# A casting DMA in place of ScalarE's rounding of x, and four slots for x's two parts

## The edit

From group 4 on, x_hi isn't written by ScalarE from the loaded x; a DMA on GpSimd's queue reads x from memory and writes it as fp32r. GpSimd issues the cast for group g+2 ahead of the addition for group g, and waits before it for TensorE's last step of group g-2, whose slot it fills. x_hi and x_lo have four slots instead of three. The loads of x into x_in stay, as the scores and the addition still read them.

```diff
-    ADJ, GR, PW, PH, WR, XR = 8, 10, 2, 3, 3, 4
+    ADJ, GR, PW, PH, WR, XR = 8, 10, 2, 3, 4, 4
...
+    CAST = 4
...
+        x_hi_cast = [sem(f"x_hi_cast{i}") for i in range(WR)]
...
             for g in range(ADDED, NG):
+                if g + 2 >= CAST and g + 2 < NG:
+
+                    if g + 2 > WR:
+                        pool.wait_ge(multiplied, c.last_step_of(g + 2 - WR) + 1)
+                    pool.dma_start(x_hi[:, (g + 2) % WR, :, 0:c.F], x_g[g + 2]).then_inc(x_hi_cast[(g + 2) % WR], 16)
                 pool.wait_ge(x_neg_ready, g - ADDED + 1)
+                wait_for_x(pool, g)
                 pool.dma_start(x_lo[:, g % WR, split(g), :], x_split(g), accum_op=ALU.add).then_inc(
                     x_lo_added[g % WR], 16)
...
             def high_x(g):
+                if g >= CAST:
+                    return
                 wait_for_x(act, g)
...
             def negated_x(g):
-                act.wait_ge(x_hi_ready, g)
+                if g < CAST:
+                    act.wait_ge(x_hi_ready, g)
+                else:
+                    act.wait_ge(x_hi_cast[g % WR], 16 * ((g - CAST) // WR + 1))
                 nc.scalar.mul(x_lo[:, g % WR], x_hi_read[:, g % WR, :, 0:c.F], -1.0).then_inc(x_neg_ready, 1)
```

## What the kernel has to compute

```python
def gnn(X, A, W, r):                      # X 8192x256, A 8192x8192 int32
    Wh = X @ W.T
    s_i, s_j = Wh @ r[:256, 0], Wh @ r[256:, 0]
    e = s_i[:, None] + s_j[None, :]
    e = jnp.where(e >= 0, e, 0.2 * e)
    e = jnp.where(A == 0, -jnp.inf, e)
    return jax.nn.gelu(jax.nn.softmax(e, axis=1) @ Wh, approximate=False)

out = layernorm(x + gnn(x, adj, W, r))
```

## The kernel as it stood

| | before |
|---|---|
| median of 3 runs (range) | 215.05 us (214.51 to 215.74) |
| the profiled execution: its time, its slowest core's span | 214.94 us, 213.1 us |
| PE busy | 202.7 us, 95% |
| DVE busy | 192.3 us, 90% |
| ACT busy | 177.8 us, 83% |
| POOL busy | 17.4 us, 8% |
| DMA moved | 51.17 MB |
| hardware queue q1; GpSimd's queue q0 (share of 16 engines) | 57.3%; 17.4% |
| the chain that ended last: PE, DMA | 78%, 13% |

### Its profile

The page is one execution under the profiler, slowest core; times in us unless marked ns, Lnnn a source line. Parts: engine busy times, 40 slices in busy tenths (PEclk is TensorE's granted clock), DMA queues, the critical chain, the costliest instruction groups (busy, mean ns, idle before and its releaser), DMA issues.

```text
span 213.1 us, 4242 instructions; the slowest of 8 cores (211.6 to 213.1 us)
## 1 busy us (share of the span) xinstructions
PE 202.7 (95%) x1602; PEld 198.0 (93%) x1602; DVE 192.3 (90%) x344; ACT 177.8 (83%) x224; POOL 17.4 (8%) x34
## 2 busy tenths in 40 slices
PE   8899998999999999999999999999999999999960
PEld 7688987999999999999999999999999999999940
DVE  0878989999999999999999999999999999975780
ACT  2789989999999998989898989999999965183471
POOL 2000101010101010101010101001010100000140
PEclk9999999999999999999999999999999999999996
DMA  5999999999999999999999997999840500000212
GB/s 159 303 318 321 306 316 343 316 380 302 337 337 372 298 378 307 385 290 371 290 348 290 301 314 252 312 364 303 272 86 17 98 3 0 0 5 2 75 51 82
DMA packets 10952, 51.17 MB, mean 240 GB/s; under 512 B 1200, under 2 KB 2480, under 8 KB 6960
## 3 DMA queue, kind: packets, MB, share of 16 engines
q1 hardware_dynamic: 8912, 43.52, 57.3%
q0 software_dynamic: 2016, 7.34, 17.4%
HBM read 42.47 MB, written 1.05 MB: 204 GB/s over the span
## 4 chain that ended last, share of the span: by engine, by line
PE 78%; DMA 13%; ACT 2%; DVE 2%; issue 1%; SPq 1%; POOL 0%; POOLq 0%; ACTq 0%
PE acc L842 25%; PE acc L835 25%; PE acc L836 25%; DMA adj_in<-adjT 13%; ACT gates L514 1%; PE acc L191 1%; SPq L435 1%; PE acc L202 1%; PE acc L203 1%; PE acc L204 1%; ACT P_hi L552 1%; DVE stats L234 0%; SPq L452 0%; DVE y L252 0%; DVE y L228 0%
## 5 line engine op out<-in xcount | busy, mean ns | idle before, releaser
L835 PE MATMUL acc<-x_hi,P_hi 128*128 128x258 f32 x480 | 116.3, 283 | 0.9 <-ACT P_hi L552 0.9
L836 PE MATMUL acc<-x_lo,P_hi 128*128 128x256 f32 x480 | 115.9, 282 | 0.0
L835 PEld LDWEIGHTS acc<-x_hi,P_hi 128*128 128x128 f32 x480 | 90.6, 189 | 1.1 <-issue 1.1
L836 PEld LDWEIGHTS acc<-x_lo,P_hi 128*128 128x128 f32 x480 | 90.5, 189 | 0.0
L693 DVE SCALAR_TENSOR_TENSOR weights<-R_row,X,gates 128x1024 f32<-128x1024 f32 (+1 forms) x72 | 78.3, 1127 | 3.3 <-ACT gates L514 1.2
L708 DVE SCALAR_TENSOR_TENSOR P_lo<-weights,V,P_hi 128x1024 fp32r<-128x1024 f32 (+1 forms) x68 | 75.2, 1147 | 0.5 <-ACT P_hi L552 0.5
L552 ACT ACTIVATE P_hi<-weights,V 128x1024 fp32r<-128x1024 f32 (+1 forms) x68 | 68.0, 1042 | 6.0 <-DVE weights L693 5.7
L514 ACT ACTIVATE gates<-adj_in 128x2048 uint8<-128x2048 int32 (+2 forms) x40 | 61.7, 1557 | 2.4 <-DMA adj_in<-adjT 2.3
L842 PE MATMUL acc<-x_hi,P_lo 128*128 128x258 f32 x480 | 63.3, 282 | 0.4 <-DVE P_lo L708 0.4
L842 PEld LDWEIGHTS acc<-x_hi,P_lo 128*128 128x128 f32 x480 | 59.7, 189 | 0.6 <-DVE P_lo L708 0.6
L496 POOL DMA_DIRECT2D x_lo<-x_in x14 | 12.3, 876 | 153.2 <-ACT x_lo L544 153.2
(11 more groups left out here) (75 smaller groups left out, 87.1 us busy)
## 6 DMA issues: line engine op xcount, KB each, us to landing
adj_in<-adjT SPq DMA_DIRECT2D x31, 1024.0 KB, 13.3
x_in<-x SPq DMA_DIRECT2D x14, 512.0 KB, 15.4
x_lo<-x_in POOLq DMA_DIRECT2D x14, 512.0 KB, 10.2
out<-y SPq DMA_DIRECT2D x8, 128.0 KB, 2.0
x_res<-x SPq DMA_DIRECT2D x2, 256.0 KB, 3.9
adj_in<-adjT SPq DMA_DIRECT2D x2, 256.0 KB, 5.7
adj_in<-adjT SPq DMA_DIRECT2D x1, 512.0 KB, 7.1
x_res<-x SPq DMA_DIRECT2D x1, 512.0 KB, 7.8
```

Source lines behind the costliest of these rows:

```text
L835: nc.tensor.matmul(m.acc[:, v, 0:WC], weight, x_hi[:, g % WR, place, :], start=False, stop=False)
L836: nc.tensor.matmul(m.acc[:, v, 0:c.F], weight, x_lo[:, g % WR, place, :], start=False, stop=False)
```

## A guess before measuring

TensorE was taken to bound the kernel, at 11.45 us a group, with additions now landing late behind casts. About 18 us of waits, put as 17 in the sum, gave 215 + 17 = 232 us, range 217 to 249.

## On the chip

Change in run time: +15.9%.

The changed kernel takes 251.31 us (247.6 to 252.47, 4 runs) against 214.83 us for the kernel before (214.51 to 215.74): a ratio of 1.1587, 95% interval [1.1528, 1.1646]. The profiled execution took 247.6 us, its slowest core's span is 245.8 us, 32.7 us more than before.

A forecast was written before the change was run, and what follows sets the result against it.

The forecast's parts named there:

- TensorE bounds the kernel and ScalarE's saved conversions bring nothing: Where the change acts, TensorE sets the pace; taking 1.03 us per group from ScalarE removes nothing from the path.
- The loss by an addition with one group of time for two transfers: On GpSimd's queue: cast and addition get 11.45 us; each wait is shared by two groups, about 1.8 us each.
- nearly 3 us of the DMA engines: On the DMA engines: a cast of 512 KB takes another 3 us per group, like an addition.
- 15 us for cast and addition together: On GpSimd's queue: estimated time for both transfers to land, against 11.45 us for one group.
- (15 - 11.45) us: TensorE's wait for a late addition, shared by two groups: about 18 us over ten to twelve groups.
- The 7.4 to 10.6 us for the addition alone: Landing time of the addition into x_lo without a cast, with DMA engines already full.
- the lead of the additions: Before the change: addition issued at 88.77 us, five steps or some 29 us before TensorE needs it.
- The step on the DMA's total, 14 us a group against 11.45: Per group in 80 us: hardware queue 8.3, additions 3.0, cast another 3 us; part absorbed from 150 us.

The follow-up runs named there:

- the second: Kernel before plus 12 casting DMAs of 512 KB on GpSimd's queue into two unread tiles in turn, GpSimd waiting for the cast before the last: 237.11 us, ratio 1.094.

## Review

### Why the prediction was right in its way and half the size

The forecast was 232 us, 17 us more, in a range of 217 to 249 us. The measured excess is twice that, 34 us by the ratio of 1.159, so the time lies at the upper end of the range: 249 us by the ratio, 251.3 us by the median. The direction and the path were right, and half of the size.

**The main cause.** The time went up because the addition into x_lo for a group is issued only after TensorE's group before the last, behind a cast in the same queue, and has one group of TensorE, 11.45 us, to land. Behind a cast, with the hardware queue full or a burst of loads around both, the addition took 17 to 21 us four times. TensorE waited 23.3 us for additions, and restarted from each of the three long waits at the lower clock, 9.3 us more. With the addition put ahead of the late wait and the cast, all traffic kept, the kernel took 229.9 us instead of 251.3; with the late wait and no cast 220.0; with four slots alone 215.1. The late wait alone costs 5 us, the casts with the addition first 15 us, and both in the order of the change 34 us. In the run with the casts from group 8 on only, the losses moved to the groups from 6 on and the time was still 247.0 us. There the additions without a cast ahead landed in 10.9 to 11.5 us, and the first one behind a cast in 21.8 us, with six loads under way in either case.

**What held.** TensorE bounds the kernel and ScalarE's saved conversions bring nothing: ScalarE is busy 11.7 us less, and now waits 34.3 us for TensorE (and 9.4 us for two casts). The loss by an addition with one group of time for two transfers, shared with the group before it where that one had waited too, is what the trace shows. A cast does cost nearly 3 us of the DMA engines: (26.1% + 51.3%) of 245.8 us less 74.7% of 213.1 us is 31 us for twelve, 2.6 each.

**The step that was mis-sized: 15 us for cast and addition together.** It was one number where there are two cases. Seven times, with one to three loads of the hardware queue under way at its issue, the addition landed in 7.4 to 13.1 us and cost 2.8 us in all. Four times it took 17.0 to 20.7 us (0.8 us more, counted from the cast ahead of it): twice with six loads under way, once with three and three more within 4 us, once inside a burst of four. The forecast spread (15 - 11.45) us evenly over ten to twelve groups and called it 18 us, then 17 in the sum (by its own terms 18 to 21); in fact four additions cost 5.7, 1.9, 6.8 and 6.1 us, 20.5 of 23.3. That this part came out near in its sum is luck, as its shape is another. The 7.4 to 10.6 us for the addition alone were those of the four issued from 88 to 122 us; the five issued from 34 to 78 us took 10.4 to 12.0 us before the change already.

**Terms that were missing.** TensorE's clock: 1602 matmuls were busy 212.0 us instead of 202.7, 9.3 us more, as after its waits of 5.7, 6.8 and 6.1 us it ran at 1.2 GHz for some 5 us (a stretch of one such group: 14.2 us busy for a work of 11.5). And the feedback through SyncE: late additions free the slots of x_in late, SyncE's queue waited 65.7 us for them, and then sent a load of x and three of adjacency from 165.6 to 169.5 us, around the very addition that TensorE needed at 177.4 us, issued at 166.4; it took 17.0 us. That the burst is what held it is argued from the times; no run took the burst alone away.

**A step that was wrong: the lead of the additions.** Before the change the addition was said to be issued five steps or 29 us before its use, from one row in mid-kernel. Three steps, 17 us, is right: the four tiles of group 1 are steps of one tile, and five comes out if they are counted as two pairs. At the start there is less: for groups 3 and 4 the additions were issued at 34.35 and 47.35 us and landed 12.0 and 11.3 us later, 2.5 and 1.6 us before TensorE ended the group ahead at 48.8 and 60.2 us. That is why even casts that nothing reads cost 20 to 21 us (235.96 and 237.11 us in two forms): in the second the additions for groups 3 and 5 took 18.3 and 18.8 us and came 3.9 and 4.8 us too late without any change of order.

**The step on the DMA's total, 14 us a group against 11.45.** It pointed the same way, but the changed kernel is not set by it: with the addition put first and all traffic kept, TensorE was full from 110 to 170 us with every cast running, at 342 to 344 GB/s, where the engines' share before the change was 0.96 to 0.63; leaving ten loads of x out of that kernel and of the changed one gave 230.1 and 246.4 us. The sum of the traffic in the later part isn't the price. Before 110 us, where the engines were full already, extra work showed as longer landings, where the slack at the start is 2 us; that the total also counts there isn't excluded.

**What stays open.** How much of the early 15 us comes from ScalarE's waits for the cast (26.8 us with the addition first, though off TensorE's path for the most part), how much from the additions' landing and how much from the engines' total was not separated. By 80 us five casts had been issued in that kernel; at 2.6 us each that would be 13 us, an estimate from the shares above. No run took load off the queues before 40 us. Five slots for x's parts, which would give the pair a second group, weren't tried.

### What to carry to other kernels

A wait put ahead of an issue on an in-order queue holds everything behind it: count for each later transfer the time from its new issue to its use, at the earliest groups too, not at one in mid-kernel. Take landing times from the stage with the most transfers under way, and with what the change puts ahead of the transfer in its queue. Remember that a full TensorE regains nothing, and that here it paid 2 to 3 us of lower clock after each long pause on top. Moving 1 us of work from an engine with slack to DMA engines with a busy share of 1.0 bought nothing here and lengthened the transfers under way.

### What the runs showed of the hardware

Of the same pair of transfers (cast and addition of 512 KB, 0.8 us apart in one queue) the addition landed in 8.7 us with one load of the hardware queue under way and in 20.7 us with six; without a cast ahead and with six it landed in 10.9 to 11.5 us. Casts that nothing reads, in four pieces a partition, took 27.4 to 31.1 us when issued behind an addition between 35 and 79 us. The size of the pieces moved the delay between queues at equal totals: with 1 KB pieces adjacency 15.0 and additions 16.2 us, with 4 KB pieces 20.2 and 11.1 us. More transfers didn't raise the rate of full engines: 329 to 340 GB/s in the three stretches from 20 to 110 us before, 309 to 325 with the casts and the addition first. Behind a wait of 6.84 us TensorE's granted clock was 0.50 and a matmul took 0.215 us instead of 0.12.
